# Where the edge keys of the second graph layer are marked and sorted, and where the edge loops' messages and comparison rows live

### What is the reference?

```python
def _deform_fusion(x, w_off, b_off, w, b, gamma, beta):
    offset = conv_general_dilated(x, w_off, ...) + b_off
    ...
    sampled = corner(y0, x0, (1 - fy) * (1 - fx)) + corner(y0, x0 + 1, (1 - fy) * fx) + corner(y0 + 1, x0, fy * (1 - fx)) + corner(y0 + 1, x0 + 1, fy * fx)
    out = jnp.einsum('bckp,ock->bop', sampled, w.reshape(w.shape[0], C, K * K))
    ...

def _forward(x, edge_index, W_gat, att_src, att_dst, b_gat, ln_gamma, ln_beta, W1, b1, W2, b2):
    h = (x_flat @ W_gat).reshape(M, HEADS, NUM_EXPERTS)
    ...
    e = jax.nn.leaky_relu(a_src[src] + a_dst[dst], negative_slope=0.2)
    e_max = jax.ops.segment_max(e, dst, num_segments=M)
    ee = jnp.exp(e - e_max[dst])
    denom = jax.ops.segment_sum(ee, dst, num_segments=M)
    alpha = ee / (denom[dst] + 1e-16)
    msg = h[src] * alpha[:, :, None]
    agg = jax.ops.segment_sum(msg, dst, num_segments=M).reshape(M, HEADS * NUM_EXPERTS) + b_gat
    ...
    # aggregated scores choose 2 of 4 experts per token, whose networks are summed
```

### What does the change do?

The key work of layer 2 becomes three generators, whose pieces VectorE runs one (or, in the sort, two) at the end of each tile of the tap loop, which is written out in full for VectorE. The edge list of layer 2 is loaded into words that the tap loop has finished with, and its keys live in `BIG`. GpSimd's maximum over partitions moves between tiles 16 and 17. Layer 0 keeps its order. In both layers, the message tile and the three rows that one-hot comparisons read, of which one is a new copy for the wide comparison, are put into two PSUM banks. Several semaphores are shared by the layers.

```diff
-        edges = [idx_all, lo_all.bitcast(I32)]
+        edges = [[idx_all, lo_all.bitcast(I32)], None]
+        key_homes = [(key[0], key[1], rank, hi_all), tuple(BIG[:, k * EC:(k + 1) * EC] for k in range(4))]
...
-        iota_many = sb("iota_many", [P, NT])
...
-        iota_hi = sb("iota_hi", [P, NT])
+        iota_row, iota_hi, iota_many = ps[7][:, 0:P], ps[7][:, P:P + NT], ps[7][:, P + NT:P + 2 * NT]
...
-        msg = sb("msg", [P, GT, ROW_S])
+        msg = ps[6][:, 0:GT * ROW_S].rearrange("q (t f) -> q t f", t=GT)
...
-        def dve_edge_keys(dve, ch, l):
+        def dve_mark_keys(dve, ch, l):
...
             ch(nc.vector.tensor_scalar(src, src, float(N - 1), None, ALU.min))
+            yield
...
             for j in range(SECTIONS):
                 ch(nc.vector.tensor_scalar(b, a, bits_of(KEY_ONE + (SECTIONS - 1 - j) * BUCKET_KEY), 0.0, ALU.is_ge, ALU.add, accum_out=cnt[:, j + 1:j + 2]))
+                if j % 4 == 3:
+                    yield
...
+        def dve_fill_keys(dve, ch, l):
...
             for j in range(1, SECTIONS):
                 ch(nc.vector.scalar_tensor_tensor(b, rank, short[:, j:j + 1], b, ALU.is_le, ALU.add))
+                if j % 2:
+                    yield
...
+        def dve_sort_keys(dve, l):
...
                               nc.vector.tensor_tensor(y[:, :, 1, :], x[:, :, 0, :], low, ALU.min), l)
                     turn = 1 - turn
                     half //= 2
+                    yield
...
-            dve_edge_keys(dve, ch, l)
+            if l == 0:
+                for _ in dve_mark_keys(dve, ch, 0):
+                    pass
+                for _ in dve_fill_keys(dve, ch, 0):
+                    pass
+                for _ in dve_sort_keys(dve, 0):
+                    pass
+            dve_split_keys(dve, ch, l)
...
-                lane.issue(nc.vector.tensor_tensor(many_lo[s], over(lo_wide[:, bass.ds(counted_column, GT)], P, 2), over(iota_lo, GT, 1), ALU.is_equal))
+                lane.issue(nc.vector.tensor_tensor(many_lo[s], over(lo_wide[:, bass.ds(counted_column, GT)], P, 2), over(iota_row, GT, 1), ALU.is_equal))
...
+        MARKED_BY = 16
...
+            with pool.Fori(0, MARKED_BY // 2) as i:
+                taps(i)
+            pool_spans(pool, 1)
+            with pool.Fori(MARKED_BY // 2, NT // 2) as i:
+                taps(i)
...
+            dve.sem_inc(sem("edges_room"), 1)
...
-            with dve.Fori(0, NT // 2) as i:
...
+            mark, fill, sort = dve_mark_keys(dve, ch, 1), dve_fill_keys(dve, ch, 1), dve_sort_keys(dve, 1)
+            for m in range(NT):
+                s = m % 2
+
+                put_quads(slice(m + 1, m + 2), 1 - s)
+                dve.wait_ge(sem(f"got_q{s}"), (m // 2 + 1) * (16 * TAPS))
...
+                if m < MARKED_BY - 2:
+                    next(mark, None)
+                elif m > MARKED_BY and next(fill, "filled") == "filled":
+                    for _ in range(2):
+                        next(sort, None)
```

More of the change, by code:

```diff
@@ L277, in program @@
         pos, low, frac = [carve(at + i * POSN, POSN).rearrange("q (t k a) -> q t k a", t=NT, a=2) for i in range(3)]
+        edges[1] = [carve(at + k * EC, EC, P, I32) for k in range(2)]
+        assert 2 * EC <= 4 * POSN
         low_i = carve(at + 3 * POSN, POSN, P, I32).rearrange("q (t k a) -> q t k a", t=NT, a=2); at += 4 * POSN
@@ L468, in paired, with sp_edges @@
             return w.rearrange("c (v two p) -> c two v p", two=2, p=P)[:, r]
+        def sp_edges(sp, l):
+            for k, name in enumerate(("src", "dst")):
+                sp.dma_start(edges[l][k], A[f"{LAYER[l]}_{name}"]).then_inc(sem(f"edges_loaded{l}"), 16)
         def sp_gat(sp, l):
             sp.wait_ge(sem("stage_done"), (1, 5)[l])
-            for k, name in enumerate(("src", "dst")):
-                sp.dma_start(edges[k], A[f"{LAYER[l]}_{name}"]).then_inc(sem(f"edges_loaded{l}"), 16)
-            sp.dma_start(W_gat, A[f"{LAYER[l]}_W_gat"]).then_inc(sem(f"gat_w_loaded{l}"), 16)
+            if l == 0:
+                sp_edges(sp, 0)
+            sp.dma_start(W_gat, A[f"{LAYER[l]}_W_gat"]).then_inc(sem("gat_w_loaded"), 16)
             for r in range(2):
-                sp.dma_start(W1_pairs(r, 2), paired(A[f"{LAYER[l]}_W1"], r)).then_inc(sem(f"gat_w_loaded{l}"), 16)
-            sp.dma_start(W2[:, 0:4 * C], A[f"{LAYER[l]}_W2"]).then_inc(sem(f"gat_w_loaded{l}"), 16)
+                sp.dma_start(W1_pairs(r, 2), paired(A[f"{LAYER[l]}_W1"], r)).then_inc(sem("gat_w_loaded"), 16)
+            sp.dma_start(W2[:, 0:4 * C], A[f"{LAYER[l]}_W2"]).then_inc(sem("gat_w_loaded"), 16)
             sp_mix(sp, LAYER[l], NE)
@@ L480, in sp_gat @@
             sp.wait_ge(sem("node_rows"), l + 1)
-            sp.dma_start(tab_s.rearrange("(t q) f -> q t f", q=P), srow[:, :, :]).then_inc(sem(f"tables{l}"), 16)
-            sp.wait_ge(sem(f"tables{l}"), 16)
-            sp.dma_start(many_row[:, :], tab_s[N - 1:N, :].to_broadcast([P, ROW_S])).then_inc(sem(f"many_row{l}"), 16)
+            sp.dma_start(tab_s.rearrange("(t q) f -> q t f", q=P), srow[:, :, :]).then_inc(sem("tables"), 16)
+            sp.wait_ge(sem("tables"), 16 * (l + 1))
+            sp.dma_start(many_row[:, :], tab_s[N - 1:N, :].to_broadcast([P, ROW_S])).then_inc(sem("many_row"), 16)
         def bucket_plan(eng, q):
@@ L497, in counted_from, with pool_spans @@
             return eng.value_load(plan[0:1, 3, q:q + 1], min_val=0, max_val=EC // PAIR - 2)
+        def pool_spans(pool, l):
+            pool.wait_ge(sem("counted"), l + 1)
+            nc.gpsimd.partition_all_reduce(spans[:, 1].rearrange("q k b -> q (k b)"), spans[:, 0].rearrange("q k b -> q (k b)"), P, RMAX).then_inc(sem("spanned"), 1)
         def pool_gat(pool, l):
-            pool.wait_ge(sem(f"counted{l}"), 1)
-            nc.gpsimd.partition_all_reduce(spans[:, 1].rearrange("q k b -> q (k b)"), spans[:, 0].rearrange("q k b -> q (k b)"), P, RMAX).then_inc(sem(f"spanned{l}"), 1)
+            if l == 0:
+                pool_spans(pool, 0)
             pool.wait_ge(sem("gmax_part"), l + 1)
             nc.gpsimd.partition_all_reduce(gmx[:, 1, :], gmx[:, 0, :], P, RMAX).then_inc(sem("gmax"), 1)
-            pool.wait_ge(sem(f"tables{l}"), 16)
-            pool.wait_ge(sem(f"planned{l}"), 1)
+            pool.wait_ge(sem("tables"), 16 * (l + 1))
+            pool.wait_ge(sem("planned"), l + 1)
             def gather(s, n):
@@ L526, in bits_of @@
             return float(np.array([n], np.uint32).view(np.float32)[0])
-        def dve_edge_keys(dve, ch, l):
+        def dve_mark_keys(dve, ch, l):
             dve.wait_ge(sem(f"edges_loaded{l}"), 32)
-            src, dst = edges
-            a, b = key
+            src, dst = edges[l]
+            a, b, rank, valid = key_homes[l]
             ai, bi, ri = a.bitcast(I32), b.bitcast(I32), rank.bitcast(I32)
-            valid = hi_all
             ch(nc.vector.tensor_scalar(ri, dst, NODE_BITS, None, ALU.logical_shift_right))
@@ L553, in dve_edge_keys @@
             ch(nc.vector.tensor_scalar(reach, cnt[:, 1:], cnt[:, SECTIONS:], float(EC), ALU.subtract, ALU.add))
-            nc.vector.tensor_scalar(spans[:, 0, 2, :], reach, -1.0, None, ALU.mult).then_inc(sem(f"counted{l}"), 1)
+            nc.vector.tensor_scalar(spans[:, 0, 2, :], reach, -1.0, None, ALU.mult).then_inc(sem("counted"), 1)
+        def dve_fill_keys(dve, ch, l):
+            a, b, rank, valid = key_homes[l]
+            ri = rank.bitcast(I32)
             ch(nc.vector.tensor_tensor_scan(rank, ones_wide, valid, 0.0, ALU.add, ALU.subtract))
             ch(nc.vector.scalar_tensor_tensor(rank, valid, float(16 * EC), rank, ALU.mult, ALU.add))
-            dve.wait_ge(sem(f"spanned{l}"), 1)
+            yield
+            dve.wait_ge(sem("spanned"), l + 1)
             most, reach_most, reach_least = [spans[:, 1, k, :] for k in range(3)]
@@ L597, in dve_edge_keys @@
             ch(nc.vector.tensor_copy(plan[:, :, 0:BUCKETS], plan_f[:, 0:4, 0:BUCKETS]))
+        def dve_sort_keys(dve, l):
             turn = 0
+            key = key_homes[l]
             block_size = 2
@@ L612, in dve_edge_keys, with dve_split_keys @@
                     half //= 2
+                    yield
                 block_size *= 2
-            sorted_bits = key[turn].bitcast(I32)
-            other, spare = key[1 - turn].bitcast(I32), rank.bitcast(I32)
+            assert turn == 0
+        def dve_split_keys(dve, ch, l):
+            sorted_bits, other, spare = [v.bitcast(I32) for v in key_homes[l][0:3]]
             ch(nc.vector.tensor_scalar(idx_all, sorted_bits, N - 1, None, ALU.bitwise_and))
@@ L622, in dve_edge_keys @@
             ch(nc.vector.tensor_copy(iota_lo, iota_r[:, :]))
+            ch(nc.vector.tensor_copy(iota_row, iota_r[:, :]))
             ch(nc.vector.tensor_scalar(iota_many[:, :], iota_r[:, 0:NT], float(KEY_ONE >> HI_AT), None, ALU.add))
```

(35 more changed lines are left out.)

### What does the profiler show before the change?

How to read it: one execution, slowest core, us unless ns; L and a number is a source line. 1 busy time by engine, 2 the same in 40 slices (tenths; PEclk the granted TensorE clock), 3 DMA queues, 4 the chain that set the end, 5 groups by cost and what they waited for, 6 DMA issues and landing times.

```text
span 5332.3 us, 67977 instructions
## 1 busy us (share of the span) xinstructions
PE 2767.8 (52%) x16531; PEld 1931.1 (36%) x16573; DVE 2953.1 (55%) x5964; ACT 1542.4 (29%) x3896; POOL 2203.3 (41%) x2161
## 2 busy tenths in 40 slices
PE   5400566666666574822332210056666666555698
PEld 2100455555552252322222210045555555225222
DVE  4698466666665525133333369936666666543544
ACT  1100355555543211000000000035555554320444
POOL 1000477777760000077777710037777777000000
PEclk9755555555558755955555555555555555875899
DMA  3000211111110001133333210021111111000000
GB/s 106 18 0 0 26 8 8 8 8 8 8 7 0 4 0 26 42 90 90 91 91 91 90 42 0 0 25 8 8 8 8 8 8 8 0 9 16 1 0 16
DMA packets 142299, 131.49 MB, mean 25 GB/s; under 512 B 86280, under 2 KB 121864, under 8 KB 141240
## 3 DMA queue, kind: packets, MB, share of 16 engines
q0 software_dynamic: 75776, 91.03, 9.4%
q1 hardware_dynamic: 66424, 39.21, 3.3%
HBM read 102.45 MB, written 21.36 MB: 23 GB/s over the span
## 4 chain that ended last, share of the span: by engine, by line
PE 38%; DVE 23%; POOL 13%; issue 11%; ACT 8%; DMA 6%; DVEq 1%; POOLq 0%; ACTq 0%; SPq 0%
PE ps L838 11%; POOL ARENA L1309 11%; DMA got_s<-tab_s,idx_s 5%; PE ps L1106 4%; PE ps L1125 4%; DVE ARENA L609 3%; DVE ARENA L610 3%; PE ps L822 2%; PE ps L1421 2%; POOL got_s L512 2%; PE ps L829 2%; PE ps L427 2%; ACT Y L772 2%; ACT T L772 1%; DVE ARENA L550 1%
## 5 line engine op out<-in xcount | busy, mean ns | idle before, releaser
L512 POOL DMA_INDIRECT got_s<-tab_s,idx_s x1504 | 1498.0, 996 | 539.1 <-issue 404.2
L1309 POOL DMA_INDIRECT ARENA<-quads,idx_q x576 | 654.6, 1137 | 354.9 <-DVE idx_q L1350 179.8
L768 ACT ACTIVATE ARENA<-ARENA,lo_s 128x128 bf16<-128x128 f32 x1504 | 480.4, 389 | 35.0 <-ACT lo_s L764 0.4
L838 PE MATMUL ps<-T 128*128 128x160 f32 x1504 | 465.5, 491 | 12.3 <-DVE T L699 12.3
L838 PE MATMUL ps<-Y 128*128 128x160 f32 x1504 | 459.6, 486 | 15.3 <-DVE Y L699 14.2
L325 PE MATMUL ps<-ident,Y 128*64 128x128 f32 x384 | 62.2, 312 | 773.2 <-DVE Y L308 767.7
L1361 DVE TENSOR_TENSOR ARENA<-ARENA 128x2304 f32<-128x2304 f32 x64 | 163.8, 2560 | 489.7 <-DMA ARENA<-quads,idx_q 489.7
L1046 DVE TENSOR_TENSOR ARENA<-ARENA,ps 128x512 f32<-128x512 f32 x390 | 250.6, 684 | 298.2 <-ACT ARENA L1074 298.2
L838 PEld LDWEIGHTS ps<-T 128*128 128x128 f32 x1504 | 394.9, 330 | 14.7 <-issue 14.4
L838 PEld LDWEIGHTS ps<-Y 128*128 128x128 f32 x1504 | 389.7, 326 | 20.0 <-issue 19.3
L1442 PE MATMUL ps<-ident,ARENA 128*128 128x128 f32 x256 | 69.6, 427 | 542.5 <-DVE ARENA L1365 542.5
(11 more groups left out here) (363 smaller groups left out, 6023.4 us busy)
## 6 DMA issues: line engine op xcount, KB each, us to landing
got_s<-tab_s,idx_s POOLq DMA_INDIRECT x1504
quads<-zerob SPq DMA_DIRECT2D x1, 9344.0 KB, 30.2
ARENA<-quads,idx_q POOLq DMA_INDIRECT x576, 2.7
quads<-Y SPq DMA_DIRECT2D x128, 64.0 KB, 1.7
BIG<-BIG SPq DMA_DIRECT2D x3, 2048.0 KB, 12.0
X<-in_x_tok SPq DMA_DIRECT2D x1, 2048.0 KB, 8.0
ARENA<-in_L_src SPq DMA_DIRECT2D x2, 1024.0 KB, 4.8
ARENA<-in_L_dst SPq DMA_DIRECT2D x2, 1024.0 KB, 7.2
```

The lines of the kernel that those rows point to most:

```text
L512: nc.gpsimd.indirect_dma_start(got_s[s][:, t, :], None, tab_s, bass.IndirectOffsetOnAxis(idx_s[s][:, t:t + 1].bitcast(U32), 0)).then_inc(s ...
L768: nc.scalar.activation(apart[:, t, :], iota_lo, ACT.Abs, bias=lo_s[s][:, t:t + 1], scale=-1.0).then_inc(sem(f"apart_ready{l}"), 1)
L838: mm = nc.tensor.matmul(ps[4 + q % 2][:, 0:HI * ROW_S], lo_hot[s][:, t, :], spread[s][:, t].rearrange("q i f -> q (i f)"), start=False, st ...
L1309: nc.gpsimd.indirect_dma_start(got_q[s][:, k, :, :].rearrange("q d c -> q (d c)"), None, quads, bass.IndirectOffsetOnAxis(idx_q[s][:, k:k ...
```

### How fast was the old version?

| what | us |
|---|---|
| median of the runs | 5328.69 |
| the profiled execution | 5334.09, span 5332.3 |
| VectorE busy | 2953.1 (55%) |
| GpSimd busy | 2203.3 (41%) |
| TensorE busy | 2767.8 (52%) |
| gathers of the tap loop (L1309), 576 | 654.6 busy, 1.137 each |
| gathers of the edge loops (L512), 1504 | 1498.0 busy, 0.996 each |

### What happened to the run time?

Change in run time: -3.6%.

The changed kernel takes 5141.79 us (median of 4 runs, 5141.05 to 5143.95) against 5328.4 us for the kernel before on the same chip: a ratio of 0.9644 (95% interval 0.9633 to 0.9656), 187 us less. The profiled execution took 5141.64 us, its span 5139.8 us.

What follows compares the result with a forecast made beforehand. GpSimd's gathers were taken to set the tap loop's pace, with layer 2's key work standing alone on VectorE before the change. Terms: 5329 - 274 + 97 - 20 = 5132 us; predicted 5130 us, range 5065 to 5190.

Steps and rivals of the forecast that it cites:

- The key work leaves the path: Layer 2's load and sort of edges, alone on VectorE on the path that sets the end: 274 us saved.
- A gather is held by a long VectorE operation beside it: Tap loop: a gather starting inside a long VectorE operation waits for its end, 2.55 instead of 0.94 us.
- The price in the tap loop: Tap loop: sort, fill and marking pieces between tiles hold or delay GpSimd, adding 97 us in all.
- the sort tile: Tap loop: sort operations of 1.2 us hold GpSimd by about 1.5 us a tile, over 33 tiles.
- The filling: Tap loop: operations twice as long as the sort's hold GpSimd by about 2.4 us in each of 9 tiles.
- the marking: Tap loop: four marking pieces of some 9 us overrun the slack, adding 26 us.
- Any long operation holds gathers: Tap loop: a gather starting inside any long VectorE operation is held until it ends, whatever its operands; no separate size.
- late indices: Tap loop: marking pieces of some 9 us overrun the 5.7 us of slack before GpSimd takes up the next tile's indices.
- The edge loops: Both layers' edge loops: if PSUM operands hold gathers less, at most 75 us come back; 20 us taken.
- The slower PSUM access that the forecast feared: Edge loops: slower access to PSUM would eat the gain; 0.1 us more per visit in the slower case.
- The case put for a slower kernel: 64 tap-loop tiles lose over 4.3 us each, giving back 274 us, and PSUM slows visits: 5365 us; chance of slower 0.03.

### Why was the prediction right where it was, and where it was not?

The prediction was 5130 us, 5065 to 5190, faster with a chance of 0.95; 5142 us was measured. The main cause of the gain: layer 2's key work (building, counting and sorting a key per edge), which with its load took 274 us on VectorE alone, now runs between the tiles of the tap loop, while VectorE would wait for gathers. With all of it put after the last tile again, and the rest of the change kept, the kernel took 5276.9 us instead of 5141.8: 135 of the 187 us gained.

- **The key work leaves the path: 274 us.** Right. From the last tile's multiply to the first visit of the edge loop, 435.9 us became 161.4, 274.5 less.
- **A gather is held by a long VectorE operation beside it.** Right for the sort and for the filling of buckets, whose operations read two operands from SBUF: held gathers took 1.91 to 1.98 us beside the sort and 2.08 to 3.06 beside the filling's comparisons, instead of 0.95. To see which property of the operation holds them, the sort steps were replaced by copies of the same count, length and place, each with a zero as second operand. With the zero in SBUF gathers took 1.92 us and the kernel 5139.6; with the zero in PSUM and nothing else different, 0.95 and 5074.5 us. The Trainium skill states the condition (SBUF — State Buffer, "Who interferes with whom"): a VectorE instruction with two SBUF inputs contends with a GpSimd instruction that reads SBUF, one with at most one SBUF input, outside the modes that use two ports, does not. This trace agrees, 1.92 against 0.95 us.
- **The price in the tap loop: 97 us forecast, 113.8 measured.** The mis-sized term is the sort tile (a tile at whose end VectorE runs two sort steps): 1.5 us forecast; measured, 14.94 us against 12.88 for a tile of the run with the key work at the end, 2.05 us in each of 33 tiles, 67.8 us in all. Of the four operations of such a tile two each hold one gather for nearly their whole length: the gathers that start just after an operation began take 1.92 and 1.97 us, about 1 us more than the others each. The filling was put at 9 tiles and is 10; it cost 32.6 us (22 forecast), and the nine tiles of the marking (building and counting keys) 20.6 (26 forecast). The loop written out for VectorE, which the forecast left out, gave 7.2 back.
- **Any long operation holds gathers.** Wrong as put. The counting operations of the marking, 2.29 us each with one SBUF input, hold none: 25 gathers start inside one, and none takes more than 0.95 us, as the rows below show for three. Their price is late indices, as the forecast had it for pieces of some 9 us: GpSimd waited for indices after each of the four pieces of counts, 10.7 us in all. (A fifth wait, 2.4 us, falls in the first sort tile.) The four pieces ahead of the counts do hold gathers, for up to 2.72 us, and cost 11 of the marking's 20.6 us.
- **The edge loops: 20 us forecast, 34.4 measured.** The mechanism was put as a condition, that operands in PSUM hold gathers less, and gathers are indeed held less; the size was low. With messages and rows in SBUF again and nothing else undone the kernel took 5172.9 us, 31 more, and a gather there 989 instead of 944 ns. In layer 0's loop VectorE's wait for gathered rows fell from 60.0 to 16.3 us, and the share of their landing in the chain of waits (600 to 1500 us) from 14.2 to 1.0%, while that of TensorE's scattering matmuls rose from 30.7 to 42.4%. A visit of layer 2 went from 5.27 to 5.18 us (541 gathers in 700 us). Nearly all held gathers were those beside the operation that spreads the messages: between 600 and 1500 us, 149 started inside it in the kernel before, and 134 of them took more than 1.0 us; with the messages in PSUM 30 did, and none took more than 0.95. One visit before and one after:

```profile
641.94 0.82 DVE L699 TENSOR_TENSOR Y<-hi_hot,msg 128x640 f32<-128x640 f32 x1
...
642.46 1.12 POOL L512 DMA_INDIRECT got_s<-tab_s,idx_s  x1 [0.31 <-DVE idx_s L667]
```

```profile
609.48 0.82 DVE L740 TENSOR_TENSOR Y<-hi_hot,ps 128x640 f32<-128x640 f32 x1
...
609.90 0.94 POOL L524 DMA_INDIRECT got_s<-tab_s,idx_s  x1 [0.30 <-DVE idx_s L708]
```

Shorter operations may have a part in the 31 us too. The two longest of VectorE got only some 5 ns shorter (692 to 687 for the wide comparison, 820 to 815 for the spreading), but in layer 0's loop the copy of the indices ahead of the gathers went from 240 to 203 ns on average, and ScalarE's write into the message tile from 199 to 169. How the 31 us divide between these and the held gathers was not tried. The slower PSUM access that the forecast feared does not show: the product that writes the messages took 227 ns on average in SBUF and 229 in PSUM, and the other operations named got shorter.

The two mis-sized terms, +17 and -14 us, nearly cancel by luck, so the sum came nearer than its parts. The case put for a slower kernel, more than 4.3 us lost in each of 64 tiles and slower operands in PSUM, did not come about: the 52 tiles with key work lost 121 us, 2.3 on average. (Its terms add up to 5367 us, where 5365 was put.)

The timeline of the changed kernel in a marking tile (VectorE's counts and GpSimd's gathers):

```profile
2343.20 2.29 DVE L566 TENSOR_SCALAR_CACHE_REDUCE BIG<-BIG 128x2048 f32<-128x2048 f32 x1
...
2343.32 0.95 POOL L1356 DMA_INDIRECT ARENA<-quads,idx_q  x1 [0.30 <-issue]
...
2344.57 0.95 POOL L1356 DMA_INDIRECT ARENA<-quads,idx_q  x1 [0.30 <-issue]
...
2345.53 2.29 DVE L566 TENSOR_SCALAR_CACHE_REDUCE BIG<-BIG 128x2048 f32<-128x2048 f32 x1
...
2345.82 0.94 POOL L1356 DMA_INDIRECT ARENA<-quads,idx_q  x1 [0.30 <-issue]
```

Gathers start inside the counts and take 0.95 us all the same.

### What carries over to other kernels?

Work that depends only on inputs can be cut into pieces and put where its engine waits; the pieces must be over before what they delay is needed (here 5.7 us of slack for indices). Look also at what the piece shares with the engine that sets the pace: here two sort steps with two SBUF operands beside indirect gathers cost 2 us a tile, and copies of the same length with one operand in PSUM nothing that shows (12.9 us a tile, as without key work). Read that price per gather, by the length of gathers beside each kind of operation, and not from the busy shares.

### What did the runs show of the hardware?

```profile
2266.00 1.23 DVE L547 TENSOR_SCALAR BIG<-ARENA 128x2048 int32<-128x2048 int32 x1
2267.26 1.23 DVE L548 TENSOR_SCALAR BIG<-BIG 128x2048 f32<-128x2048 int32 x1
```

```profile
2266.12 2.48 POOL L1356 DMA_INDIRECT ARENA<-quads,idx_q  x1 [0.31 <-issue]
```

These rows are the timeline of the changed kernel's first tile, VectorE's first and GpSimd's second. The gather lasts through both operations, to 2268.60 us, 0.1 us after the second. The same section of the Trainium skill (SBUF — State Buffer, "Who interferes with whom") names `tensor_scalar`, but not the form that also writes out its accumulator, among the operations that can take the port pair which VectorE and GpSimd share. The two rates and the two outcomes agree with it: the shift is such a `tensor_scalar`, the count writes an accumulator.
